# Second attention: denominators copied by halves to their rows, one logarithm per pair of heads

**Profiler page.** How to read it: one execution, slowest core, us unless ns; L and a number is a source line. 1 busy time by engine, 2 the same in 40 slices (tenths; PEclk the granted TensorE clock), 3 DMA queues, 4 the chain that set the end, 5 groups by cost and what they waited for, 6 DMA issues and landing times.

```text
span 989.9 us, 14565 instructions; the slowest of 8 cores (984.8 to 989.9 us)
## 1 busy us (share of the span) xinstructions
PE 805.9 (81%) x4096; PEld 343.2 (35%) x4096; DVE 629.7 (64%) x1002; ACT 598.2 (60%) x833; POOL 202.3 (20%) x345
## 2 busy tenths in 40 slices
PE   1574587689995889968879899988988989988967
PEld 1221233234442344423333344433333333333323
DVE  6799989967799677987408964465435432552263
ACT  3498474564565554652234666678888788888800
POOL 2002111311112120111004421152223213430010
PEclk9868698899998899998899999999999999999999
DMA  8959545477673559623789214230211021001102
GB/s 199 212 101 206 83 169 86 160 212 155 185 204 105 182 161 181 200 89 115 214 261 330 76 72 149 107 102 7 82 63 55 11 86 64 23 1 43 43 2 85
DMA packets 43006, 120.81 MB, mean 122 GB/s; under 512 B 3504, under 2 KB 22960, under 8 KB 39728
## 3 DMA queue, kind: packets, MB, share of 16 engines
q1 hardware_dynamic: 32528, 105.19, 33.0%
q0 software_dynamic: 10400, 14.68, 10.7%
HBM read 97.32 MB, written 39.32 MB: 138 GB/s over the span
## 4 chain that ended last, share of the span: by engine, by line
PE 47%; DVE 21%; issue 11%; ACT 11%; DMA 6%; POOL 2%; DVEq 1%; SPq 1%; ACTq 0%; POOLq 0%
PE PTR L633 12%; PE PJB L838 9%; DVE R L952 5%; ACT XNS L1413 4%; PE PKV L626 4%; PE PJA L633 4%; PE PJB L633 3%; PE PTR L626 3%; PE PKV L815 3%; PE PJA L815 3%; PE PJA L626 3%; DMA q_s<-R 3%; DMA X<-x 2%; PE PJB L626 2%; DVE X L1122 1%
## 5 line engine op out<-in xcount | busy, mean ns | idle before, releaser
L1413 ACT ACTIVATE XNS<-PKV 128x1024 bf16<-128x1024 f32 x128 | 130.6, 1021 | 51.6 <-PE PKV L815 51.6
L626 PE MATMUL PKV<-R 128*128 128x512 bf16 x512 | 133.9, 420 | 34.1 <-DVE R L930 29.7
L838 PE MATMUL PJB<-XNS,R 128*128 128x512 bf16 (+3 forms) x640 | 144.9, 349 | 9.5 <-DVE X L1123 8.7
L633 PE MATMUL PTR<-RING,XNS 128*128 128x512 bf16 x384 | 96.9, 388 | 9.6 <-DVE XNS L1155 9.6
L596 POOL TENSOR_SCALAR_AFFINE_SELECT XNS<-XNS 128x256 bf16<-128x256 bf16 x128 | 53.9, 433 | 230.8 <-ACT XNS L1413 195.9
L1413 ACT ACTIVATE XNS<-PJA 128x1024 bf16<-128x1024 f32 x96 | 98.2, 1023 | 0.0
L626 PEld LDWEIGHTS PKV<-R 128*128 128x128 bf16 x512 | 53.6, 106 | 109.7 <-issue 62.4
L633 PE MATMUL PJA<-RING,XNS 128*128 128x512 bf16 x192 | 56.5, 461 | 41.5 <-ACT XNS L1249 36.3
L838 PEld LDWEIGHTS PJB<-XNS,R 128*128 128x128 bf16 x640 | 59.6, 98 | 76.1 <-issue 19.8
L641 PE MATMUL PTR<-IDENTB,LNB 128*128 128x128 bf16 x512 | 42.6, 233 | 39.6 <-DVE LNB L1010 20.3
L1283 ACT ACTIVATE R<-PKV,CNT 128x512 f32<-128x512 f32 x32 | 21.9, 684 | 84.5 <-PE PKV L626 84.2
(11 more groups left out here) (126 smaller groups left out, 1402.6 us busy)
## 6 DMA issues: line engine op xcount, KB each, us to landing
X<-x SPq DMA_DIRECT2D x16, 512.0 KB, 9.8
RING<-wsg_s SPq DMA_DIRECT2D x4, 2048.0 KB, 12.7
x_s<-X SPq DMA_DIRECT2D x12, 512.0 KB, 3.2
RING<-woa_s SPq DMA_DIRECT2D x3, 2048.0 KB, 12.2
RING<-wvb_s SPq DMA_DIRECT2D x3, 2048.0 KB, 10.9
RING<-wq_s SPq DMA_DIRECT2D x3, 2048.0 KB, 11.6
RING<-wkb_s SPq DMA_DIRECT2D x3, 2048.0 KB, 10.0
RING<-x_s SPq DMA_DIRECT2D x12, 512.0 KB, 3.2
```

The costliest lines, as they stand in the source:

```text
L626: ins = t_.matmul(out, w[:, i * 1024 + c0:i * 1024 + c0 + 128], src[:, i * 512:i * 512 + 512], start=(i == 0), stop=(i == 7))
L633: ins = t_.matmul(out, src[:, i * 512 + t * 128:i * 512 + t * 128 + 128], w[:, i * 1024 + h * 512:i * 1024 + h * 512 + 512], start=(i == 0 ...
L838: ins = t_.matmul(PO2[h][:, q0:512], VS[kt // 4][:, va + h * 64:va + h * 64 + 128], pb[:, h * 512:h * 512 + nq], start=(i == 0), stop=(i = ...
L1413: s_.activation(pb, ps[:], AF.Exp, scale=0.125).then_inc(a_exp, 1)
```

**Old kernel.**

| what | us |
|---|---|
| median of three runs | 994.23 (992.0 to 994.69) |
| the profiled execution | 991.4 |
| its span, slowest core (core 3) | 989.9 |
| TensorE matmul busy | 805.9 (81%) |
| VectorE busy | 629.7 (64%) |
| ScalarE busy | 598.2 (60%) |
| GpSimd busy | 202.3 (20%) |

**Computes.**

```python
x = x + L0_attn_a(layernorm(x))
x = x + layernorm(x) @ sign(weight).T
# second attention
Q, K, V = ln @ Wq.T + bq, ln @ Wk.T + bk, ln @ Wv.T + bv   # 16 heads of 64
wei = (Q @ K.T) / sqrt(64)
att = softmax(where(causal, wei, -inf), axis=-1)
x = x + (att @ V) @ Wo.T + bo
x = x + layernorm(x) @ sign(weight).T
```

**Patch.**

`take` copies each accumulator in two halves: first the denominators of both heads, into `LD`, each to the rows in which its head's sums lie, then the sums into `OC`. `recip` takes one logarithm of all 128 rows of `LD` in place. The semaphore `v_oc` counts four copies a pair where it counted two; the logarithm waits for the first two, the next pair's value products for all four.

```diff
@@ av(n), TensorE
                     if c * 8 + p > 0:
-                        t_.wait_ge(v_oc, 2 * (c * 8 + p))
+                        t_.wait_ge(v_oc, 4 * (c * 8 + p))
@@ take(pc) and norm(pc), VectorE
-                v.tensor_copy(OC[:, 0:512], PO2[0]).then_inc(v_oc, 1)
-                v.tensor_copy(OC[:, 512:1024], PO2[1]).then_inc(v_oc, 1)
+                v.tensor_copy(LD[0:64, :], PO2[0][64:128, :]).then_inc(v_oc, 1)
+                v.tensor_copy(LD[64:128, :], PO2[1][0:64, :]).then_inc(v_oc, 1)
+                v.tensor_copy(OC[0:64, 0:512], PO2[0][0:64, :]).then_inc(v_oc, 1)
+                v.tensor_copy(OC[64:128, 512:1024], PO2[1][64:128, :]).then_inc(v_oc, 1)
 
             def norm(pc):
                 c, p = pc // 8, pc % 8
                 v.wait_ge(a_r, pc + 1)
+                v.wait_ge(v_oc, 4 * pc + 4)
@@ recip(pc), ScalarE
-                s_.wait_ge(v_oc, 2 * pc + 2)
-                if pc > 0:
-                    s_.wait_ge(a_r, pc)
-                s_.activation(LD[0:64, :], OC[64:128, 0:512], AF.Ln).then_inc(a_nl, 1)
-                s_.activation(LD[64:128, :], OC[0:64, 512:1024], AF.Ln).then_inc(a_nl, 1)
-                s_.wait_ge(a_nl, 2 * pc + 2)
+                s_.wait_ge(v_oc, 4 * pc + 2)
+                s_.activation(LD, LD, AF.Ln).then_inc(a_nl, 1)
+                s_.wait_ge(a_nl, pc + 1)
                 if pc > 0:
                     s_.wait_ge(v_nm, 2 * pc)
                 s_.activation(RC, LD, AF.Exp, scale=-1.0).then_inc(a_r, 1)
```

**Predicted.** TensorE was taken to set the pace through most of the second attention, with the change acting at pair handovers; 11 us (long pairs) plus 5 (early pairs), less about 0.6 at the end, made about 15 more: 1009 us, range 998 to 1019.

**After the run.** Slower: a run takes 6.1% more time than it did.

The kernel after took 1050.97 us (median), the kernel before, timed beside it, 994.46 us: ratio 1.0614, 95% interval 1.0567 to 1.0661, or 56.5 us more.

A forecast was written before the change was run, and what follows sets the result against it.

The forecast's parts named there:

- the direction, and the chain that gives it: Slower at 0.84; at each handover later copies delay value products, then scores, then the next softmax exponential by some 0.7 us.
- the saved logarithm shortens a branch that no longer ends last: At the handover the reciprocal ends about 0.65 us earlier, but the next exponential needs scores and starts some 0.7 us later.
- a half copy costs a whole one: On VectorE, a copy of 64 rows was taken to cost what one of 128 does, about 0.69 us.
- the way to the other side: Half-row copies take half the time, accumulators come free as before, kernel ends near 980 us; faster was given 0.10.
- the end behind the last take would gain about 0.6 us: At the kernel's end, a gain of about 0.6 us was claimed.
- 0.7 us lost per handover of chunks 2 and 3: At the handovers of the sixteen long pairs, about 0.7 us lost each, 11 us in all.
- moved the release by 1.3 to 1.4 us: At each handover two more VectorE copies let the accumulators come free 1.3 to 1.4 us later.
- 0.3 us for each of the sixteen early pairs, 5 us in all: At the handovers of the sixteen early pairs, perhaps 0.3 us lost each, 5 us together.
- with more TensorE work between to hide the copies: In the sixteen early pairs, more TensorE work was said to hide the copies, leaving perhaps 0.3 us lost each.
- no term for the clock: The sum held only handover losses and the end's gain; TensorE was described at full clock from 800 to 840 us.

**Why the prediction named the right side and a quarter of the size.**

**The main cause.** A handover is the place where one pair of heads leaves the two accumulators to the next, the take is VectorE's copying of them, and a chunk is 512 queries. The next pair's value products wait for the last of VectorE's copies, and with four copies instead of two the accumulators come free 3.0 us behind the start of the take, not 1.44. Two kernels with the same work on every engine, two full copies and two extra VectorE operations a pair, took 1015.19 us when the value products waited for the copies only and 1055.86 us when they waited for the extra operations too. The first of them shows the other part: in the first chunk (chunk 0), where VectorE was busy 6.75 us of a pair's 7.19, its extra work by itself cost 19.7 us, against 19.2 us that the change cost there, and in the three other chunks 1.1 us. So the 56.5 us are some 19 us of VectorE's work in the first chunk, with what the clock lost there, and some 37 us of late release in the others: about 24 us of waiting and 13 us of a TensorE clock that fell behind the wait.

**Right: the direction, and the chain that gives it.** The prediction said that the saved logarithm shortens a branch that no longer ends last, since the exponential behind it must wait for scores that stand behind the late value products. With the logarithm split in two again, and the four copies kept, the kernel took 1050.26 us against 1050.97: the saving is worth nothing there. With the second logarithm left out of the kernel before (the head 1 rows get a reciprocal of 1), the time was 981.3 us against 993.64 for the kernel before: without the late release a logarithm less paid about 12 us.

**Right: a half copy costs a whole one.** 0.68 to 0.69 us at 64 rows as at 128; the way to the other side, half-row copies in half the time, didn't happen. That the end behind the last take would gain about 0.6 us held too: 48.9 us before (941.01 to 989.9), 48.3 after, and 48.8 with the logarithm put back.

**Somewhat small: 0.7 us lost per handover of chunks 2 and 3.** With matmuls filling the gap so that the clock stayed up, the sixteen handovers cost 15.95 us more than before, 1.0 us each. The forecast moved the release by 1.3 to 1.4 us; it moved by 1.56, and the softmax exponential behind it from 3.40 to 4.39 us behind the start of the take, which is the 1.0 us. Of the two full copies the second started 0.61 us behind the first (826.81, 827.42), before the first had ended; the half copies start 0.72 us apart, each about 0.03 us after the one before it has ended. The Trainium skill ("VectorE: DVE Perf Modes", section "Two Vector instructions with no wait between them") says that a VectorE instruction whose input or output starts in another group of 32 rows than the last one's in that memory is held until all earlier ones have finished. By that rule each half copy is held, since its input, its output or both start in another group, and the starts 0.72 us apart agree. No run here tried other halves.

**Wrong: 0.3 us for each of the sixteen early pairs, 5 us in all.** They cost 32 us, the clock's share included. The step that failed is "with more TensorE work between to hide the copies". In chunk 0 TensorE's work hides nothing, because VectorE sets the pace: from take to take VectorE's busy time went from 6.75 to 8.63 us and the pair from 7.19 to 9.23 (at full clock both). In chunk 1 TensorE was busy the whole 11.97 us of a pair before; after, it waits 1.06 us for the copies and the pair takes 13.20. Where an engine has no idle time, there is no slack that hides a wait on it.

**Wrong: no term for the clock.** The forecast left TensorE at its full clock. The gap before the value products grew from 0.1 to 0.5 us to 1.8 to 2.1 us in chunks 2 and 3, and behind nine of these sixteen gaps the granted clock went from 1.00 to 0.50 for about 3.4 us. Four to eight unused matmuls in the gap kept it at 1.00 throughout chunks 1 to 3; the takes there came 13.1 us sooner than without them, although the wait for the copies was the same. So of the 37 us in chunks 1 to 3, 24 are the wait (1.0 us at each of 24 handovers) and 13 the clock. In chunk 0 VectorE's work and the clock aren't told apart by a run: there the unused matmuls came too late, as the bank that they write was emptied behind the take. Two neighbouring pairs show the size: 9.23 us at clock 1.00 and 11.34 us at 0.70. Three of the seven pairs there ran at 0.70, so by an estimate from these two some 6 of the 19 us are the clock's.

**What to carry to other kernels.**

When a copy that frees an accumulator is split, count what it adds between the last matmul into the accumulator and the first one that may overwrite it, not only what it saves behind it: here an operation on 64 rows cost as much as one on 128, and the release came with the last. Read the slack of the engine that gets the work for each stage from its own window; 64% busy over the span hid a stage at 94%. And treat a TensorE gap that grows as two costs, the wait and the clock behind it; a few unused matmuls in the gap tell them apart, if the bank that they write is free in time.

**What the runs showed of the hardware.**

The clock's answer to a gap isn't the same each time: after a gap of 2.06 us it fell to 0.50 and the pair took 21.76 us, after gaps of 1.93 us it fell behind some pairs and not behind others (the pair from 920.17 kept 1.00 and took 20.23 us). What decides it wasn't settled. Matmuls whose results nothing reads shortened the kernel by 10 us. The Trainium skill ("TensorE: Matmul & The Clock Gate", section "What's actually happening") describes the lower clock as the default that activity lifts; these rows, 0.50 behind gaps and 1.00 where the gaps were filled, agree.
